# Small VectorE operands in a PSUM bank, a row sum read from PSUM, and gathers without an index bound

### Which function is being tuned?

```python
def _graph_conv(x, src, dst, out_norm_src, in_norm_dst, W, b):
    xn = x * out_norm_src[:, None]
    msg = xn[src]
    agg = jax.ops.segment_sum(msg, dst, num_segments=N_NODES)
    agg = agg * in_norm_dst[:, None]
    return agg @ W + b
...
h = jax.nn.relu(_graph_conv(x, src, dst, src_norm, dst_norm, W1, b1))
h = jax.nn.relu(_graph_conv(h, src, dst, src_norm, dst_norm, W2, b2))
...
kj = k[src] + e
alpha = jnp.sum(q[dst] * kj, axis=-1) / jnp.sqrt(jnp.float32(C))
m = jax.ops.segment_max(alpha, dst, num_segments=n)
a = jnp.exp(alpha - m[dst])
s = jax.ops.segment_sum(a, dst, num_segments=n)
a = a / (s[dst] + 1e-16)
out = jax.ops.segment_sum(a[..., None] * (v[src] + e), dst, num_segments=n)
...
x = _layernorm(x + _L0_gnn_ref(x, src, dst, L0_gnn_W1, L0_gnn_b1, L0_gnn_W2, L0_gnn_b2), axis=-1)
x = _layernorm(x + _L1_gnn_ref(x, edge_attr_32, edge_index, ...), axis=-1)
```

### Which lines change?

- The statistics of the layer norms (sum and reciprocal spread), the scores and reciprocal sums of a step, the per-edge factors of a pass, the first bias and a copy of the step's norm lie in PSUM bank 1. They are the second operands of many VectorE operations.
- Bank 1 held the first dense transposes. These move to bank 3, which the third dense transposes also use, and TensorE waits for the copies out of it.
- In round 1 VectorE reads the product in PSUM, takes the maximum with 0 and adds the row in one operation; ScalarE's operation before it is gone.
- The 2352 main gathers are issued without an index bound.

```diff
@@ -246,38 +246,45 @@
...
         kvin = [sb(f"kvin{b}", [D + DE + 1, T * P]) for b in range(2)]
-        alpha8 = sb("alpha8", [P, 2 * SL])
         d8 = sb("d8", [P, 2, 2 * SL])
         e8 = sb("e8", [P, 2, 2 * SL])
-        r8 = sb("r8", [P, 2 * SL])
         x1b = [sb(f"x1b{b}", [P, FS]) for b in range(2)]
...
-        def ln_buffers(name):
-            return {"xc": B[name + "_xc"], "sq": B[name + "_sq"],
-                    **{k: sb(f"{name}_{k}", [P, T]) for k in ("sum", "ss", "std", "rstd")}}
+        ps = [ctx.enter_context(nc.psum_tensor(f"ps{k}", [P, 1024], F32)) for k in range(4)]
+        psA, psB, psC, psD = ps
+        bank = lambda k: ps[k // 2][:, k % 2 * 512:(k % 2 + 1) * 512]
+        trz, trd = bank(0), [bank(k) for k in (3, 2, 3)]
+        mmz, mmd = bank(4), [bank(k) for k in (5, 6, 7)]
+        own = bank(1)
+        per_edge = own[:, 0:EC]
+        relu_p = own[:, EC:EC + D]
+        alpha8, r8 = (own[:, EC + 2 * SL * k:EC + 2 * SL * (k + 1)] for k in range(2))
+        statistics = own[:, EC + D:512]
+        norm_p = statistics[:, 6 * SL:6 * SL + T]
+        def ln_buffers(name, at):
+            return {"xc": B[name + "_xc"], "sq": B[name + "_sq"], **{k: sb(f"{name}_{k}", [P, T]) for k in ("ss", "std")},
+                    "sum": statistics[:, at:at + T], "rstd": statistics[:, at + SL:at + SL + T]}
...
-        lnb = {k: ln_buffers(k) for k in ("lna", "lnb", "lne")}
+        lnb = {k: ln_buffers(k, 2 * SL * j) for j, k in enumerate(("lna", "lnb", "lne"))}
...
-        ps = [ctx.enter_context(nc.psum_tensor(f"ps{k}", [P, 1024], F32)) for k in range(4)]
-        psA, psB, psC, psD = ps
-        bank = lambda k: ps[k // 2][:, k % 2 * 512:(k % 2 + 1) * 512]
-        trz, trd = bank(0), [bank(k) for k in (1, 2, 3)]
-        mmz, mmd = bank(4), [bank(k) for k in (5, 6, 7)]
...
                  "idx_made consts_stored relu_made "
-                 "aux_two aux_done ext_stored gc_extract gc_maskF gc_msg gc_carry gc_agg gc_z gc_zT gc_zTc gc_mm gc_relu gc_y "
+                 "aux_two aux_done ext_stored gc_extract gc_norm gc_maskF gc_msg gc_carry gc_agg gc_z gc_zT gc_zTc gc_mm gc_relu gc_y "
                  "pairs_cleared "
@@ -584,7 +591,7 @@
...
                                             in_offset=bass.IndirectOffsetOnAxis(ap=idx[:, c * T + t:c * T + t + 1], axis=0),
-                                            bounds_check=bound, oob_is_err=False).then_inc(ld["got" if phase == 0 else "gat"][c % 2], 16)
+                                            ).then_inc(ld["got" if phase == 0 else "gat"][c % 2], 16)
@@ -776,13 +783,19 @@
...
-            def turn_x1(s):
+            def turn_x1(s, p1):
+                if p1.dense:
+                    need(pe, S["d_trc2"], p1.n)
                 turn_dense(s, 0, x1d[s.q], LS["LA"]["LA_out"])
...
-            def turn_t2(s):
+            def turn_t2(s, before):
+                if s.dense:
+                    need(pe, S["d_trc0"], min(before, 2 * CH) if s.fixed else before)
                 turn_dense(s, 2, t2d[s.b], S["d_pre1"])
@@ -798,16 +811,19 @@
...
                 pe.wait_ge(S["gc_zTc"], s.n)
-                need(pe, S["gc_relu"], s.n - 1)
+                if s.r == 0:
+                    need(pe, S["gc_relu"], s.n - 1)
+                else:
+                    need(pe, S["gc_y"], s.c)
                 pair_products(mmz, zT, 3 + s.r, S["gc_mm"])
...
                 s, p0, p1 = (Step(r, i, j, lag) for lag in range(3))
-                turn_t2(p1)
+                turn_t2(p1, s.n - 1)
                 turn_t1(p0)
...
                 multiply_dense(p1, 2, S["d_res"])
-                turn_x1(s)
+                turn_x1(s, p1)
                 multiply_dense(p0, 1, S["d_pre1"])
@@ -828,8 +844,8 @@
...
             for j in range(2):
-                p0, p1 = (Step(2, 0, j, lag) for lag in (1, 2))
-                turn_t2(p1)
+                s, p0, p1 = (Step(2, 0, j, lag) for lag in range(3))
+                turn_t2(p1, s.n - 1)
                 turn_t1(p0)
@@ -974,12 +990,8 @@
...
                 act.wait_ge(S["gc_mm"], e.n)
-                if e.r == 0:
-                    need(act, ld["st_hn"][e.b], 16 * e.h)
-                    act.activation(flat(hnew[e.b]), mmz[:, 0:HC], ACT.Relu).then_inc(S["gc_relu"], 1)
-                else:
-                    need(act, S["gc_y"], e.c)
-                    act.activation(flat(u2), mmz[:, 0:HC], ACT.Relu).then_inc(S["gc_relu"], 1)
+                need(act, ld["st_hn"][e.b], 16 * e.h)
+                act.activation(flat(hnew[e.b]), mmz[:, 0:HC], ACT.Relu).then_inc(S["gc_relu"], 1)
@@ -1038,7 +1050,6 @@
...
                 x1_squares(s)
-                gc_relu(p0)
                 x1_std(s)
@@ -1052,7 +1063,6 @@
...
             e, e2 = Step(1, QUADS, 0, 1), Step(1, QUADS, 0, 2)
-            gc_relu(e)
             row_squares(e2)
@@ -1252,6 +1262,7 @@
...
             order(v.tensor_scalar(relu_b[1][:, :], relu_b[1][:, :], 0.0, None, ALU.max))
+            order(v.tensor_copy(relu_p, relu_b[1][:, :]))
             v.tensor_scalar(relu_b[0][:, :], relu_b[0][:, :], 0.0, None, ALU.max).then_inc(S["relu_made"], 1)
@@ -1461,7 +1472,7 @@
...
                     need(v, LS["LA"]["LA_centred"], s.n - 1)
-                    v.tensor_tensor(yd[0][:, :, :], xin[s.b][:, :, :], relu_b[1][:, :].unsqueeze(1).broadcast_to([P, T, D]),
+                    v.tensor_tensor(yd[0][:, :, :], xin[s.b][:, :, :], relu_p.unsqueeze(1).broadcast_to([P, T, D]),
                                     ALU.add).then_inc(S["d_y"], 1)
@@ -1518,7 +1529,9 @@
...
                 norm = gs[s.b][:, :, D] if s.r == 0 else norm_r[:, bass.ds(s.c * T, T)]
-                v.tensor_tensor(fj(msgF), gs[s.b][:, :, 0:D], bc(norm, D), ALU.mult).then_inc(S["gc_msg"], 1)
+                v.tensor_copy(norm_p, norm).then_inc(S["gc_norm"], 1)
+                v.wait_ge(S["gc_norm"], s.n)
+                v.tensor_tensor(fj(msgF), gs[s.b][:, :, 0:D], bc(norm_p, D), ALU.mult).then_inc(S["gc_msg"], 1)
@@ -1533,15 +1546,16 @@
...
                 need(v, S["gc_zT"], s.n - 1)
-                v.tensor_tensor(u1[:, :, :], fj(aggF[s.b]), bc(inn[int(REVERSE[s.r])][:, bass.ds(s.c * T, T)], D), ALU.mult
+                v.tensor_tensor(u1[:, :, :], fj(aggF[s.b]), bc(per_edge[:, bass.ds(s.c * T, T)], D), ALU.mult
                                 ).then_inc(S["gc_z"], 1)
...
                 if e.edges:
-                    v.wait_ge(S["gc_relu"], e.n)
+                    v.wait_ge(S["gc_mm"], e.n)
                     v.wait_ge(ld["ld_hrow"][e.b], 16 * (e.h - PAIRS + 1))
                     need(v, LS["LE"]["LE_centred"], e.c)
-                    v.tensor_tensor(u3[:, :, :], mem(u2[:, :, :], True), hrow[e.b][:, :, :], ALU.add).then_inc(S["gc_y"], 1)
+                    v.scalar_tensor_tensor(out=u3[:, :, :], in0=mem(mmz[:, 0:HC].rearrange("p (t f) -> p t f", f=D), True), scalar=0.0,
+                                           in1=hrow[e.b][:, :, :], op0=ALU.max, op1=ALU.add).then_inc(S["gc_y"], 1)
@@ -1603,6 +1617,7 @@
...
             order(v.memset(slot(aggF[1], SL - 1), 0.0))
+            order(v.tensor_copy(per_edge, inn[0][:, :]))
             quads(v, 0, gc_step_first)
@@ -1614,6 +1629,7 @@
...
             order(v.memset(slot(aggF[1], SL - 1), 0.0))
+            order(v.tensor_copy(per_edge, inn[1][:, :]))
             quads(v, 1, gc_step_second)
@@ -1643,7 +1659,7 @@
...
                 need(v, S["t_hd"], l * CH + c)
-                v.tensor_tensor(fj(hp), mem(hrow[b][:, :, :], d), bc(new[d][:, bass.ds(c * T, T)], D), ALU.mult
+                v.tensor_tensor(fj(hp), mem(hrow[b][:, :, :], d), bc(per_edge[:, bass.ds(c * T, T)], D), ALU.mult
                                 ).then_inc(S["t_hp"], 1)
@@ -1799,6 +1815,7 @@
...
                 order(v.memset(slot(aggF[1], SL - 1), 0.0))
+                order(v.tensor_copy(per_edge, new[int(REVERSE[2 + l])][:, :]))
                 for b in range(2):
```

More of the change, by code:

```diff
@@ L256, in gnn_kernel @@
         mask8f = [m[:, :, :].rearrange("p c s -> p (c s)") for m in mask8]
-        def ln_buffers(name):
-            return {"xc": B[name + "_xc"], "sq": B[name + "_sq"],
-                    **{k: sb(f"{name}_{k}", [P, T]) for k in ("sum", "ss", "std", "rstd")}}
-        def ln_sems(name):
-            return sems(" ".join(f"{name}_{k}" for k in "sum centred squared spread std rstd out".split()))
-        lnb = {k: ln_buffers(k) for k in ("lna", "lnb", "lne")}
-        LS = {k: ln_sems(k) for k in ("LA", "LB", "LE")}
         ps = [ctx.enter_context(nc.psum_tensor(f"ps{k}", [P, 1024], F32)) for k in range(4)]
@@ L272, in gnn_kernel, with ln_sems @@
         bank = lambda k: ps[k // 2][:, k % 2 * 512:(k % 2 + 1) * 512]
-        trz, trd = bank(0), [bank(k) for k in (1, 2, 3)]
+        trz, trd = bank(0), [bank(k) for k in (3, 2, 3)]
         mmz, mmd = bank(4), [bank(k) for k in (5, 6, 7)]
+        own = bank(1)
[7 more added lines that the diff above has]
```

(5 more changed lines are left out.)

### What did one profiled run look like?

One profiled execution on the slowest core, in us unless ns is written; L12 is line 12 of the kernel. 1 busy time (PEld: TensorE's weight loads), 2 busy tenths in 40 slices (PEclk: granted clock), 3 DMA queues, 4 the chain that ended last, 5 costly groups with the idle time before them and its releaser, 6 DMA issues.

```text
span 4314.4 us, 70691 instructions
## 1 busy us (share of the span) xinstructions
PE 2668.3 (62%) x14011; PEld 2215.2 (51%) x14011; DVE 3022.1 (70%) x7236; ACT 2215.0 (51%) x7192; POOL 3177.3 (74%) x2791
## 2 busy tenths in 40 slices
PE   7992004888868778767777747787844444344432
PEld 2331004777757667646767647676733434343432
DVE  8997014898879999967787768887865555545454
ACT  6882003677657788754444424444434444444443
POOL 8886467777768778757777757777747777777775
PEclk9996556899877888876566656556555555555555
DMA  4349975666646566544444424444422222223221
GB/s 79 79 82 66 69 97 138 187 198 195 186 149 187 185 191 190 183 131 121 127 131 124 129 86 129 130 124 132 124 78 83 73 83 72 83 72 83 72 83 40
DMA packets 528079, 514.66 MB, mean 119 GB/s; under 512 B 276930, under 2 KB 419057, under 8 KB 527986
## 3 DMA queue, kind: packets, MB, share of 16 engines
q1 hardware_dynamic: 338738, 422.65, 31.8%
q0 software_dynamic: 88720, 89.48, 11.5%
q10 hardware_dynamic: 100528, 1.64, 4.3%
HBM read 218.37 MB, written 324.76 MB: 126 GB/s over the span
## 4 chain that ended last, share of the span: by engine, by line
POOL 33%; issue 28%; DVE 3%; DMA 3%; PE 2%; POOLq 1%; ACT 1%; DVEq 0%; SPq 0%; ACTq 0%
POOL gs L585 27%; POOL out L662 6%; DMA gs<-tab,gi 2%; PE ps L761 1%; PE ps L753 1%; POOLq L585 1%; DMA gs<-tab_h,gi 0%; PE ps L769 0%; ACT degrees_or_dense L887 0%; POOLq L662 0%; DVE aux_or_rows L1758 0%; DVE fsc L1270 0%; PE ps L844 0%; DVE fsel L1269 0%; DVE fbm L1338 0%
## 5 line engine op out<-in xcount | busy, mean ns | idle before, releaser
L585 POOL DMA_INDIRECT gs<-tab,gi x1176 | 1365.0, 1161 | 390.5 <-issue 365.3
L761 PE MATMUL ps<-ident,gs 128*128 128x128 f32 (+1 forms) x672 | 168.4, 400 | 875.8 <-DMA gs<-tab,gi 875.4
L585 POOL DMA_INDIRECT x1b<-in_x,stage_i x392 | 466.1, 1189 | 198.4 <-issue 129.2
L769 PEld LDWEIGHTS ps<-wpair,degrees_or_dense 128*128 128x128 f32 (+1 forms) x3584 | 571.5, 213 | 69.7 <-issue 13.4
L769 PE MATMUL ps<-wpair,degrees_or_dense 128*128 128x128 f32 (+1 forms) x3584 | 596.4, 302 | 0.0
L585 POOL DMA_INDIRECT gs<-tab_h,gi x392 | 497.9, 1270 | 128.1 <-issue 127.2
L761 PEld LDWEIGHTS ps<-ident,gs 128*128 128x128 f32 (+1 forms) x672 | 103.6, 191 | 933.9 <-issue 933.7
L887 ACT ACTIVATE degrees_or_dense<-degrees_or_dense 128x64 f32<-128x64 f32 x1568 | 377.9, 244 | 324.3 <-DVE degrees_or_dense L1782 194.6
L585 POOL DMA_INDIRECT gs<-ext,stage_i x392 | 425.3, 1085 | 124.9 <-issue 123.4
L753 PE MATMUL ps<-wkv,kvin 97*128 97x128 f32 x2352 | 516.6, 409 | 0.1
L753 PE MATMUL ps<-wqs,hdT 65*128 65x128 f32 x2352 | 504.5, 401 | 2.6 <-ACT hdT L1084 2.2
(11 more groups left out here) (287 smaller groups left out, 5999.1 us busy)
## 6 DMA issues: line engine op xcount, KB each, us to landing
tab<-nodes_or_dense SPq DMA_DIRECT2D x336, 224.0 KB, 2.5
agg_blk<-aggF SPq DMA_DIRECT2D x280, 256.0 KB
hd_blk<-hd SPq DMA_DIRECT2D x168, 256.0 KB
tab<-aux_or_rows SPq DMA_DIRECT2D x168, 224.0 KB
hrow<-tab SPq DMA_DIRECT2D x168, 224.0 KB
ext<-in_x SPq DMA_DIRECT2D x56, 448.0 KB
xin<-in_x SPq DMA_DIRECT2D x112, 224.0 KB, 3.0
out<-ehots_or_sums_and_output SPq DMA_DIRECT2D x112, 224.0 KB
```

Source lines behind the costliest of these rows:

```text
L585: pool.indirect_dma_start(out=to(c % 2, t)[:, 0:width], out_offset=None, in_=table, in_offset=bass.IndirectOffsetOnAxis(ap=idx[:, c * T + ...
L761: m = pe.transpose(to[0:w * D, t // 2 * P:(t // 2 + 1) * P], tiles(t, w), ident[:, :])
L769: m = pe.matmul(to[:, t * D:t * D + w], lhs[0:w, t // 2 * P:(t // 2 + 1) * P], wpair[k][0:w, 0:w], start=False, stop=t + 2 >= T, skip_grou ...
```

### How long did it take before?

| | before |
|---|---|
| median of 3 runs | 4342.18 us (4337.96 to 4347.77) |
| profiled execution, its own time | 4316.45 us |
| its span | 4314.4 us |
| GpSimd (POOL) busy | 3177.3 us, 74% |
| VectorE (DVE) busy | 3022.1 us, 70% |
| TensorE (PE) busy | 2668.3 us, 62% |
| ScalarE (ACT) busy | 2215.0 us, 51% |
| GpSimd idle before gathers into gs, put down to its own issue | 615.9 us, 1920 times |

### Faster or slower?

New time over old: 0.9597, so faster.

The changed kernel takes 4163.28 us (median of 4 runs, 4157.34 to 4175.42) against 4340.07 us before: ratio 0.9597, 95% interval 0.9568 to 0.9626, so 177 us or 4.0% less. In a second group of runs the same program took 4193.13 us against 4348.78 us, ratio 0.9629 (0.9597 to 0.9661), 156 us less. The two intervals overlap.

A forecast was written before the change was run, and what follows sets the result against it. GpSimd's gathers were taken to bound the kernel from the first edge round on; 28, 34, 35 and 25 us made 122 us, or 4220 us, and 20 us for the bound gave 4200 us, 8 times in 10 between 4110 and 4275.

The forecast's parts named there:

- the bottleneck: Whole kernel from the first edge round on: GpSimd bounds it, its gathers following one another with 0.3 us between them.
- the lock: A gather starting inside a VectorE operation with two SBUF inputs waits for its end; one PSUM input should avoid that.
- its price for the bound: All 2352 main gathers: dropping the index bound may shorten each, allowed at 10 ns each, about 20 us.
- The second step: From the first edge round on: GpSimd's gathers run one after another, so their length sets the pace.
- The third step: Gathers beside VectorE operations with two SBUF inputs wait for their end; time above the floor 37, 110 and 200 us.
- the prediction's terms for them: Rounds 0 and 1 and the layers: freeing VectorE operations from the lock saves 122 us in sum, giving 4220 us.
- that of round 1: Round 1: gathers could give back 80 us, but VectorE limits the step, 11.1 to about 10.5 us: 34 us.
- The term of round 0: Round 0: only the scan stays in the lock, so about 28 of 37 us go.
- The term of the layers: Three transformer layers: freed operations save about 35 us in the first two and about 25 us in the last.
- the row sum's new form: Round 1: the row sum reading PSUM frees ScalarE of work that bounds nothing.
- The shared transpose bank: TensorE: sharing the bank adds waits, mostly covered by slack.
- The way to slower: Round 1: product's bank held until the late row sum, plus shared transpose bank, stretches 56 steps by over 2 us: 4400 us.

### Why was the prediction right, and where it wasn't?

The predicted time was 4200 us, in a range of 4110 to 4275 us; 4163.28 us were measured (4193.13 us in a second group of runs). The direction, the bottleneck and the lock were right. The split of the sum was not: its price for the bound was far too low, and its terms for the layers and for round 0 were too high. The total came out close because these misses go in opposite ways, and that is luck.

The main cause of the gain is the dropped index bound. Dropped alone from the kernel before, it took 4225.27 us against 4345.62 us, 120 us less, of the 177 and 156 us that the whole change gave in two groups of runs. It is the larger part in either order: with the bound kept the PSUM operands and the row sum gave some 95 us; by the ratios, the bound gave 67 to 81 us on top of them, and they gave 42 to 56 us on top of it. The shortest gather fell from 992 to 938 ns in the changed kernel, and 2352 gathers at 54 ns are 127 us. For the bound the prediction had found no price in the trace and allowed 10 ns a gather, 20 us in all. The step that failed is that term: it was five times too small. A trace in which every one of these gathers has the bound can't show its price, but GpSimd's 29 ns MOVE ahead of each gather was in it and was not followed up; it comes and goes with the bound.

The second step, that GpSimd sets the pace nearly everywhere, so that whatever a gather saves arrives in the time, was right in the main: with the bound dropped alone the layers shortened by 72 us, where 1176 x 54 ns are 64 us, and round 1, from first to last gather, by 25 us, where 392 x 54 ns are 21 us. Round 0 shortened by 12 us of its 21, as its gathers then waited 8 us more inside VectorE operations.

The third step, that a gather that starts inside a VectorE operation with two SBUF inputs waits for it, was right. The multiplication with the per-edge factors, 0.96 us long both times, made a gather that started 0.02 us into it take 1.76 us with the factor in SBUF; with the factor in PSUM one that started 0.08 us into it took 0.94 us. With the PSUM operands and the row sum alone, the bound kept, the kernel took 4249.41 us, ratio 0.9783, some 95 us less than before; the prediction's terms for them made 122 us.

Of these terms that of round 1 was right. VectorE was said to bound it once the gathers are freed, at about 10.5 us a step and 34 us less. With the bound kept the round fell by 36 us; in the full change, from first to last gather, it took 580.3 us, 10.4 us a step, and the round 38.6 us less. VectorE was busy 196 of 200 us. Taking its copy of the norm out again shortened the round by 10 us. The term of round 0, 28 us, was about twice too high: with the bound kept round 0 fell by 13 us, and its gathers' waits from 36 to 18 us. In the full change it fell by 39 us, 33 us more than with the bound dropped alone.

The term of the layers, 35 us for the first two and 25 us for the last, together 60 us, was another that failed. With the bound kept the PSUM operands and the row sum shortened the layers by 39 us, but on top of the dropped bound by nothing: 2323.3 us with the bound dropped alone, 2321.5 and 2334.3 us with the whole change, 2325.3 us with the layers' scores, sums and per-edge factors back in SBUF. The prediction took each freed operation's share of the lock as saved. The traces show it handed on: in layers 0 and 1 gathers waited 126 us before and 121 us after, the part at the freed operations gone, the part at the hd scan (a running sum with two SBUF inputs) grown from 11 to 40 us and at the message product from 30 to 48 us; with the layers' operands back in SBUF the hd scan cost 3 us and the total was 131 us. In the last layer the gathers' waits fell from 59 us with the bound dropped alone to 49 us with the whole change, and the scatters' rose from 14 to 33 us. Over all three layers that makes 204 us with the bound dropped alone and 204 and 213 us with the whole change; with the bound kept the waits did fall, from 214 to 177 us, and the time with them. That is also why the two halves, 120 and 96 us alone, don't add up; in round 1 the reason is that VectorE nearly bounds it with either half alone, busy 190 and 195 us of 200.

That the row sum's new form matters little was right: with the old row sum in the changed kernel round 1 was 5 to 8 us longer. The shared transpose bank alone wasn't tried, so what it costs is not shown. The way to slower, a round 1 stretched by 2 us a step, did not come.

### What carries over to other kernels?

And when a stage is freed of one bound, sum up the next engine's busy time in it, which here gave the length of the stage within 2% (10.5 us a step expected, 10.4 us measured).

### What did the runs show of the hardware?

The lock works in one direction here. A gather waits when a VectorE operation with two SBUF inputs is running as it starts; one that begins later mostly doesn't lengthen it, nor is it lengthened. Sorted by the operation at a gather's start, the 175 gathers of layers 0 and 1 in the changed kernel that met none lost 0.7 us in sum. What a gather loses is some 0.2 us less than the operation still had to run. The one that started 0.02 us into the 0.96 us multiplication had 0.94 us of it ahead and lost 0.77 us; over the 401 gathers of the changed kernel that met over 0.3 us of a large operation with two SBUF inputs the difference is 0.18 us in the median, and the 40 that met the last 0.2 us of one lost 0.006 us. In layer 0 of the kernel before a scan with two SBUF inputs started 0.16 us into a gather, and the two took 0.99 and 1.20 us, a shortest gather and the scan's mean. The gather had also met the last 0.24 us of another operation with two SBUF inputs, and lost nothing by it:

```profile
2400.04 0.99 POOL L585 DMA_INDIRECT gs<-tab,gi  x1 [0.30 <-issue]
2400.20 1.20 DVE L1659 TENSOR_TENSOR_SCAN hd<-maskF,hp 128x512 f32<-128x512 f32 x1
```

The Trainium skill, "SBUF — State Buffer", section "SBUF: two separate sides", says of the port pair that VectorE and GpSimd share that whichever starts first holds it for its whole instruction and the other fully blocks. For a gather that started first the trace does not bear this out, as the scan beside it was not delayed: in layers 0 and 1 of the kernel before, 96 hd scans started in the first 0.7 us of a gather and 16 did not, and both kinds have a median of 1.20 us.

A PSUM operand costs VectorE no time that shows at these sizes: the multiplication with the per-edge factors took 0.96 us with the factor in either memory. The busy times over the gathers of round 1 (core 0: window, its length, then busy us of PE, PEld, DVE, ACT and POOL, the granted clock, the DMA share and GB/s), before and after:

```profile
1255.00:1878.00 623.00, 481.56 (x2813) 417.72 (x2814) 557.10 (x1085) 480.29 (x2378) 496.60 (x392) 0.81 0.60 184
```

```profile
1208.00:1789.00 581.00, 466.91 (x2778) 402.03 (x2779) 557.35 (x1127) 456.65 (x2287) 410.57 (x392) 0.84 0.64 195
```

VectorE is busy 557 us in both, though it does one copy more in every step and reads PSUM in most operations.
